# Another order of the MoE tail's tiles, an earlier router and scatter for batch 1, and rows for the scatter loaded by GpSimd

## The edit

- The tail takes batch 2's shared tiles first, then the sorted tiles of batch 1 and batch 2, and batch 1's shared tiles last. The last shared tiles add straight into the finished output row, with the down weights already multiplied by `gb` (`rescale`).
- Batch 1's router logits end within head 6, its routing runs in head 6 (parts 54 to 92), and its scatter in head 7 from part 4 to 58, where before the routing ran in head 7 from 18 to 60 and the scatter from 60 to 92.
- The scaled rows are made by ACT (`rl_scale`) instead of DVE, stored to DRAM (`norm_scratch`), and POOL loads them into the scatter's buffer itself (`scatter_load`); DVE's own scaling for the scatter is gone.
- Batch 2's router takes its logits from the split inputs of the shared tiles (`wr2`) and needs no transposes of its own.
- The last two blocks of attention skip the way of their sums through DRAM: `proj_last` multiplies `OZ` by the weights with one more column that carries the sum, and DVE divides when it adds. Half of batch 2's squares are taken within head 7.
- Sorted tiles are fetched 7 tiles ahead in 6 slots (before: 4 ahead, 4 slots). DVE evicts the down products times `gb` instead of ACT, into 7 slots, and SP stores them. POOL multiplies and adds the residual in groups of 4 tiles (`t_mul`, `t_add`) in the middle of the tail. POOL makes the low part of the down weights.

```diff
 def norm_jobs(b):
-    return [("norm", b, i) for i in range(NT)] + [("norm_root", b)]
+    return [("norm", b, i) for i in range(NT)]
 
 
 def rlog_jobs(b):
@@ -136,11 +137,18 @@
 
 
 def route_jobs(b, n):
-    return pairs([("choose", b)] * 20, n) + pairs([("count", b)] + [("place", b)] * 24, n)
+
+    choose = [("choose", b)] * 22
+    return (pairs(choose[:3], 3) + pairs(choose[3:16], n) + pairs(choose[16:19], 3) + pairs(choose[19:], 3)
+            + pairs([("count", b)] + [("place", b)] * 24, n))
 
 
 def scatter_jobs(b):
-    return [("scatter", b, i) for i in range(NT)]
+    return staged(NT, ("scatter_load", "rest", "scatter"), b)
+
+
+def total_jobs(b):
+    return [(name, b, g) for g in range(4) for name in ("t_mul", "t_add")]
...
+    projections += spread([("proj_even", i) for i in range(8, NT)], 7 * 96 + 44, 7 * 96 + 76)
+    projections += spread([("proj_last", i) for i in range(8, 12)], 7 * 96 + 82, 8 * 96)
+    projections.sort(key=lambda x: x[0])
     for bh in range(8):
         todo = [(max(at - 96 * bh, 0), j) for at, j in maxima if at < 96 * bh + 96]
         maxima = maxima[len(todo):]
-        for block in range(4 * bh - 1, 4 * bh + 3):
+        for block in range(4 * bh - 1, min(4 * bh + 3, 30)):
...
         if bh == 4:
-            todo += spread(norm_jobs(0), 78, 95)
+            todo += spread(norm_jobs(0) + [("norm_root", 0)], 78, 95)
         rl = rlog_jobs(0)
         if bh == 5:
             todo += spread(rl[:18], 30, 92)
         if bh == 6:
-            todo += [(30, ("load_w", NE)), (30, ("load_w", 0))] + spread(rl[18:42], 4, 92)
+            todo += [(30, ("load_w", NE)), (30, ("load_w", 0))] + spread(rl[18:], 4, 50) + spread(route_jobs(0, 2), 54, 92)
         if bh == 7:
-            todo += spread(rl[42:], 4, 16) + spread(route_jobs(0, 2), 18, 60) + spread(scatter_jobs(0), 60, 92)
-            todo += spread(split_jobs(NE), 4, 40)
+            todo += spread(norm_jobs(1)[:4], 74, 84) + spread(norm_jobs(1)[4:8], 86, 95.5)
+            todo += spread(scatter_jobs(0), 4, 58) + spread(split_jobs(NE), 46, 72)
...
-TILES = ([(None, i) for i in range(NT)] + [(0, i) for i in range(NTI)] + [(1, i) for i in range(NTI)]
-         + [(None, NT + i) for i in range(NT)])
+
+TILES = ([(None, NT + i) for i in range(NT)] + [(0, i) for i in range(NTI)] + [(1, i) for i in range(NTI)]
+         + [(None, i) for i in range(NT)])
 NTL = len(TILES)
 
 
 def tail_order():
 
-    norm = norm_jobs(1)
-    last = [[x for j, p in enumerate(proj_jobs(3, qb)) for x in (norm[4 * qb - 8 + j], p)] for qb in (2, 3)]
-    side = [(-2, 9, [("z_out", 7, 3)] + last[0]),
-            (0, 1, [("z_inv", 7, 3), ("z_back", 7, 3)]),
-            (3, 9, last[1] + norm[8:]),
-            (4, 2.5, [j for ex in range(NE) for j in split_jobs(ex)]),
-            (5, 2.5, rlog_jobs(1)),
-            (25, 1, route_jobs(1, 5) + scatter_jobs(1)),
+    norm = norm_jobs(1)[8:]
+    side = [(-3, 9, [("norm_root", 1)]),
+            (-2, 9, [("proj_last", 12 + i) for i in range(4)]),
+            (-2, 2, norm + [("norm_root", 2)]),
+            (0, 1, [("rl_mm", 1, i) for i in range(NT)]),
+            (0, 1.55, [j for ex in range(NE) for j in split_jobs(ex)]),
+            (2, 1, [("rescale", 0)]),
+            (10, 1, [("rescale", 1)]),
+            (17, 1, [("rescale", 2), ("rescale", 3)]),
+            (44, 1, total_jobs(0) + total_jobs(1)),
+            (17, 1, route_jobs(1, 4)),
+            (31, 3.6, scatter_jobs(1)),
             (NT + NTI + 3, 0.5, combine_jobs(0)),
-            (NT + 2 * NTI + 1, 1, combine_jobs(1))]
+            (NT + 2 * NTI + 3, 1, combine_jobs(1))]
...
+    rest = nxT[:, :, :].rearrange("p c n -> p (c n)")[:, 0:12 * D].rearrange("p (s d) -> p s d", d=D)
+    late = W[0][:, 1, 1, 2 * 768:2 * 768 + 2 * D].rearrange("p (s d) -> p s d", d=D)
+    xr = [xg[:, i, :] for i in range(4)] + [late[:, 0, :], late[:, 1, :]]
+    yr = [yo[:, i, :] for i in range(3)] + [rest[:, i, :] for i in range(4)]
+    w2g = y12[:, 0, :, :]
+    nx1 = [y12[:, 1 + i // 2, i % 2, :] for i in range(6)]
     wsh = KA0[:, 0:2 * 768].rearrange("p (c n) -> p c n", c=2)
     wsl = KB0[:, 0:2 * 768].rearrange("p (c n) -> p c n", c=2)
+    wol = W[0][0:65, 1, 1, 2 * 768:2 * 768 + 257]
...
-                w.wait_ge(sem("w_lo"), 3 * (k - 1))
+                w.wait_ge(sem("w_up"), 2 * (k - 1))
+                w.wait_ge(sem("w_down"), k - 1)
             if ex == NE:
                 keys_free(w)
                 w.wait_ge(sem("d_gbs"), 16)
-                sp.dma_start(gbt, gbd).then_inc(sem("d_gbl"), 16)
+                sp.dma_start(gbt, gbd).then_inc(sem("d_late"), 16)
+                sp.dma_start(wol, I["woL"]).then_inc(sem("d_late"), 16)
...
         def fetch(s):
+
+            g, i = TILES[s]
+            m = s - NT
+            experts_free(w)
+            keys_free(w)
+            pe_of(w, ("proj_last", NT - 1, 0))
+            if m >= NXR:
+                w.wait_ge(sem("tx"), s - NXR + 1)
+            if g is None:
+                for k in range(NNX):
+                    w.wait_ge(*kept(token(0, NT - 1 - k)))
+                src = nrm[0, i]
+            else:
+                for r in range(NSX):
+                    w.wait_ge(sem(f"d_sx{r}"), 32 * scattered(g, r))
+                w.wait_ge(sem("d_zero"), 16 * 26)
+                src = xbuf[g][i * P:i * P + P, :]
+            sp.dma_start(xr[m % NXR], src).then_inc(sem(f"d_xr{m % NXR}"), 16)
+
+        def store(s):
             g, i = TILES[s]
             if g is None:
+                if s >= NT:
+                    w.wait_ge(sem("ys"), nth[s] + 1)
+                    sp.dma_start(tokens(out, 0)[:, i, :], X2[:, i, :]).then_inc(sem("d_out"), 16)
                 return
-            q = s % NXG
-            experts_free(w)
-            if s >= NXG:
-                w.wait_ge(sem("tx"), s - NXG + 1)
-            for r in range(NSX):
-                w.wait_ge(sem(f"d_sx{r}"), 32 * scattered(g, r))
-            w.wait_ge(sem("d_zero"), 16 * 26)
-            sp.dma_start(xg[:, q, :], xbuf[g][i * P:i * P + P, :]).then_inc(sem(f"d_xg{q}"), 16)
-
-        def gather(n):
-            b, i, s = n // NT, n % NT, n % NG
-            experts_free(w)
-            for r in range(NSX):
-                w.wait_ge(sem(f"d_sx{r}"), 32 * scattered(1, r))
-            if n >= NG:
-                added(w, n - NG)
-            w.wait_ge(sem(f"d_spill{b}"), 16)
-            sp.dma_start(xo[:, s, :], tokens(x1d, b)[:, i, :]).then_inc(sem(f"d_xo{s}"), 16)
+            r = nth[s] % NYO
+            w.wait_ge(sem("yo"), nth[s] + 1)
+            sp.dma_start(ybuf[g][i * P:i * P + P, :], yr[r]).then_inc(sem(f"d_y{r}"), 16)
+
+        def rescale(k):
+            if k == 0:
+                experts_free(w)
+                sp.dma_start(w2g, I["wexp"].rearrange("e (c p) n -> e p c n", p=P)[NE][:, :, 512:768]).then_inc(
+                    sem("d_w2"), 16)
 
         def finish(n):
             b, i = n // NT, n % NT
-            added(w, n)
-            sp.dma_start(tokens(out, b)[:, i, :], X2[:, n, :]).then_inc(sem("d_out"), 16)
+            if b:
+                w.wait_ge(sem("comb"), n + 1)
+                sp.dma_start(tokens(out, 1)[:, i, :], X2[:, n, :]).then_inc(sem("d_out"), 16)
...
         for s in range(-2, NTL + 2):
-            if 2 <= s + 4 < NTL:
-                fetch(s + 4)
+            if 0 <= s - 2 < NTL:
+                store(s - 2)
+            if NT <= s + 7 < NTL:
+                fetch(s + 7)
             run(work, TAIL[s])
...
+            if block == 31:
+                pe_of(w, ("proj_last", 11, 0))
+            elif block:
                 w.wait_ge(sem("on"), block)
             act.activation(OZ[:, :], PS[0:65, 4, :], ACT.Copy).then_inc(sem("o"), 1)
 
         def norm(b, i):
             n = b * NT + i
-            out_of(w, ("proj", 2 * b + 1, i, 0))
-            pe_of(w, ("rl_turn", 0, NT - 1, 0) if b else ("nx_turn", 1, NT - 1, 0))
+            out_of(w, ("proj_last", i, 0) if n >= NB * NT - 8 else ("proj", 2 * b + 1, i, 0))
+            w.wait_ge(sem("d_zero"), 16 * 26)
+            if b:
+                pe_of(w, ("rl_mm", 0, NT - 1, 0))
             if n:
                 w.wait_ge(sem("norm"), n)
-            act.activation(nx[:, 0, :], X2[:, n, :], ACT.Square, accum_out=ssq2[:, n:n + 1]).then_inc(sem("norm"), 1)
-
-        def norm_root(b):
-            ts = slice(b * NT, b * NT + NT)
-            w.wait_ge(sem("norm"), NT * (b + 1))
-            w.wait_ge(sem("nx"), NT * (b + 1))
+            act.activation(zero, X2[:, n, :], ACT.Square, accum_out=ssq2[:, n:n + 1]).then_inc(sem("norm"), 1)
+
+        def norm_root(g):
+            ts = root_tiles[g]
+            w.wait_ge(sem("norm"), ts.stop)
+            w.wait_ge(sem("nx"), NT if g == 0 else 2 * NT)
             act.activation(rs2[:, ts], ssq2[:, ts], ACT.Sqrt, bias=eps[:, 1:2], scale=1.0 / D).then_inc(sem("norm_r"), 1)
+
+        def rl_scale(b, i):
+            n = token(b, i)
```

(256 more changed lines are left out.)

129 lines of the change are left out of this document (62 added, 67 removed), and 2 rows, old and new, of the table READERS.

## The program it belongs to

```python
nx = rmsnorm(X, g1)                                     # latent attention, 4 heads of 64
scores = einsum('bhsd,btd->bhst', Q, Kc) / sqrt(64)
out = einsum('bhst,btd->bhsd', softmax(scores), Vc)
X = X + out.reshape(B, S, d) @ Wo.T
nx = rmsnorm(X, g2)                                     # mixture of experts, 8 experts, top 2
rw = softmax(nx @ Wr.T + expert_bias)
topw = softmax(top_k(rw, 2))
shared = (silu(nx @ sW1.T) * (nx @ sW3.T)) @ sW2.T
specialist = sum over the two chosen experts of topw * swiglu_e(nx)
x = x + gb * (X + shared + specialist)
```

## The kernel as it stood

| what | value |
|---|---|
| median of 3 runs | 1416.15 us (1414.89 to 1416.22) |
| profiled execution, own time | 1411.52 us |
| its span | 1409.6 us |
| PE busy | 1259.5 us (89%) |
| DVE busy | 1086.3 us (77%) |
| ACT busy | 909.9 us (65%) |
| POOL busy | 347.9 us (25%) |
| chain that ended last | PE 65%, DVE 13%, ACT 8%, POOL 5%, issue 4%, DMA 3% |

### Its profile

How to read it: one execution, slowest core, us unless ns; L and a number is a source line. 1 busy time by engine, 2 the same in 40 slices (tenths; PEclk the granted TensorE clock), 3 DMA queues, 4 the chain that set the end, 5 groups by cost and what they waited for, 6 DMA issues and landing times.

```text
span 1409.6 us, 18784 instructions
## 1 busy us (share of the span) xinstructions
PE 1259.5 (89%) x5896; PEld 897.9 (64%) x5896; DVE 1086.3 (77%) x2316; ACT 909.9 (65%) x1490; POOL 347.9 (25%) x381
## 2 busy tenths in 40 slices
PE   3975768999999999999989999999876899999994
PEld 2433545666666666767756767765544787887783
DVE  4867758988988878888978988989744857547688
ACT  2645756767878667767797776776637746555551
POOL 0056421112211112111112111111272001723346
PEclk9988879999999999999999999999988999999998
DMA  5001027000000000000000001000020423556644
GB/s 202 8 1 60 1 113 245 9 5 5 8 4 9 4 5 5 8 5 5 8 4 5 9 5 61 5 5 31 19 90 23 150 75 110 195 154 184 180 127 147
DMA packets 61377, 80.71 MB, mean 57 GB/s; under 512 B 12002, under 2 KB 51682, under 8 KB 61026
## 3 DMA queue, kind: packets, MB, share of 16 engines
q1 hardware_dynamic: 36384, 46.81, 10.1%
q0 software_dynamic: 10752, 21.18, 5.3%
q10 hardware_dynamic: 14146, 11.52, 2.5%
HBM read 41.79 MB, written 37.62 MB: 56 GB/s over the span
## 4 chain that ended last, share of the span: by engine, by line
PE 65%; DVE 13%; ACT 8%; POOL 5%; issue 4%; DMA 3%; ACTq 1%; POOLq 0%; SPq 0%; DVEq 0%
PE PS L1823 8%; PE PS L1752 7%; PE PS L1755 7%; PE PS L1769 7%; PE PS L1720 7%; PE PS L1772 7%; PE PS L1770 7%; DVE mx L1162 4%; PE PS L1849 4%; DVE PL L1192 3%; POOL xbuf L1544 2%; PE PS L1706 2%; POOL y L1556 2%; PE PS L1733 1%; PE PS L1807 1%
## 5 line engine op out<-in xcount | busy, mean ns | idle before, releaser
L784 ACT ACTIVATE PT<-PS 128x1024 f32<-128x1024 f32 x256 | 262.5, 1025 | 195.8 <-PE PS L1755 195.4
L1162 DVE TENSOR_REDUCE mx<-PS 128x1 f32<-128x512 f32 x512 | 344.2, 683 | 42.5 <-PE PS L1720 41.1
L1192 DVE TENSOR_TENSOR PL<-PT,PH 128x512 fp32r<-128x512 f32 x512 | 359.1, 708 | 16.5 <-ACT PH L787 15.8
L787 ACT ACTIVATE PH<-PT 128x1024 fp32r<-128x1024 f32 x256 | 271.5, 1061 | 8.1
L1769 PE MATMUL PS<-PH,VH 128*65 128x512 f32 x512 | 214.4, 419 | 2.1 <-ACT OZ L796 2.1
L1772 PE MATMUL PS<-PL,VH 128*65 128x512 f32 x512 | 204.0, 399 | 9.5 <-DVE PL L1192 9.5
L1770 PE MATMUL PS<-PH,VL 128*65 128x512 f32 x512 | 203.0, 396 | 0.0
L1720 PE MATMUL PS<-KA,Q 128*128 128x512 f32 x384 | 153.9, 411 | 11.4 <-DVE mx L1162 7.3
L1752 PE MATMUL PS<-Q,KA 128*128 128x512 f32 x384 | 129.5, 419 | 3.1 <-DMA Q<-mT 3.1
L1755 PE MATMUL PS<-Q,KB 65*128 65x512 f32 x384 | 122.3, 400 | 0.0
L1772 PEld LDWEIGHTS PS<-PL,VH 128*65 128x65 f32 x512 | 70.0, 137 | 61.8 <-DVE PL L1192 13.4
(11 more groups left out here) (244 smaller groups left out, 2485.3 us busy)
## 6 DMA issues: line engine op xcount, KB each, us to landing
xbuf<-xT SPq DMA_DIRECT2D x26, 384.0 KB, 4.4
xg<-xbuf SPq DMA_DIRECT2D x78, 128.0 KB
ybuf<-yo ACTq DMA_DIRECT2D x78, 128.0 KB
nxT<-in_wexp SPq DMA_DIRECT2D x9, 768.0 KB, 4.1
x<-in_x SPq DMA_DIRECT2D x8, 512.0 KB, 12.5
x_scratch<-x SPq DMA_DIRECT2D x2, 2048.0 KB, 7.3
Z<-z_scratch POOLq DMA_DIRECT2D x32, 128.0 KB, 3.1
nxT<-x_scratch SPq DMA_DIRECT2D x32, 128.0 KB
```

The costliest lines, as they stand in the source:

```text
L784: act.activation(PT[:, gs % 4, :], PS[:, bk:bk + 2, :].rearrange("p a n -> p (a n)"), ACT.Exp, scale=0.125).then_inc(sem("pt"), 1)
L787: act.activation(PH[:, gs % 4, :], PT[:, gs % 4, :], ACT.Copy).then_inc(sem("pt_h"), 1)
L1162: dve.tensor_reduce(mx[:, qb % 2, i, c:c + 1], PS[:, k, :], AX, ALU.max).then_inc(sem("dve_out"), 1)
L1192: dve.tensor_tensor(PL[:, gs % 4, cols], PT[:, gs % 4, cols], phf[:, gs % 4, cols], ALU.subtract).then_inc(sem("pl"), 1)
```

## A guess before measuring

PE was taken to bound the kernel where nothing else stops it, with POOL's scatter delaying it in the last head. Gains 14 + 11 + 4 + 7 = 36 us take 1416 to 1380 us, range 1354 to 1402.

## On the chip

Slower: a run takes 3.7% more time than it did.

| | before | after |
|---|---|---|
| median | 1416.11 us (8 runs, 1412.73 to 1419.79) | 1468.86 us (8 runs, 1464.44 to 1470.42) |
| ratio | | 1.0371, 95% interval 1.0355 to 1.0387 |
| span of the profiled execution | 1409.6 us | 1467.3 us |
| last copy of attention's output (`OZ`) begins | 1061.4 us | 1087.4 us |
| first sorted tile's up product | 1129.3 us | 1149.6 us |

The account below looks back on a forecast made before the run.

Parts of the forecast that it names:

- The last attention head gets back 14 of the 19 us it loses: Last attention head: spreading batch 1's scatter over 54 of 96 parts, not 32, takes back 14 of 19.1 us lost.
- The handover from attention to the tail: Between attention and tail, 1058 to 1130 us: direct projection, earlier norms and slower weight splits take back 11 of 18.6 us.
- Fetching further ahead: In the tail, 1270 to 1350 us: fetching seven tiles ahead instead of four takes back 4 of 4.7 us idle.
- The end: After PE all but stops, 18.6 us before the last result: residual moved ahead and less DVE work take back 7 us.
- The way to slower: Loop and middle tail: POOL falls behind, late z or pair stops DVE, then PE; about 1434 us, slower given 0.07.

## Afterwards

### Why the prediction was wrong

The main cause of the slowdown is POOL's queue. In the changed kernel GpSimd loads the scatter's rows itself, two tiles ahead into three slots, and so waits before each load until the scatter that it has just issued has landed: a tile of tokens takes 5.1 us where it took 2.5. Exchanging two names in the job order, so that rows are loaded one tile ahead, and nothing else, took the time from 1468.9 to 1423.8 us. That one step is 45 of the 53 us, or 42 when each time is set against the runs of the kernel before beside it: batch 2's last scatter began 44 us sooner, attention's last copy 15.5 us sooner, and a wait of PE of 24.4 us was gone.

Taken away one after the other, three things made up 93 us. The first two stand in POOL's queue; of the third, 21 us do:

| step | time | difference |
|---|---|---|
| the changed kernel | 1468.9 us | |
| rows loaded one tile ahead, not two | 1423.8 us | -45 |
| and half of the residual moved behind the first gathers | 1404.6 us | -19 |
| and batch 1's router and scatter in their old places | 1375.5 us | -29 |

The kernel before took 1416.1 us, or 1413.6 in the runs beside the last three steps. So what is left of the change is worth 38 us. The shares hold in this order of steps; they need not be the same in another.

The profiled executions, cut into four stretches (us), show where the time went. "Relieved" is the kernel of the last line above:

| stretch | before | changed | relieved | forecast gain | gain when relieved |
|---|---|---|---|---|---|
| start to attention's last copy | 1061.4 | 1087.4 | 1044.1 | 14 | 17.3 |
| to the first sorted tile's product | 67.9 | 62.2 | 62.5 | 11 | 5.4 |
| to the last down product | 265.2 | 301.3 | 251.1 | 4 | 14.1 |
| to the end | 15.1 | 16.4 | 16.1 | 7 | -1.0 |

Point by point:

- *The last attention head gets back 14 of the 19 us it loses, since the scatter is spread over 54 parts from its start instead of 32 near its end.* This is the step that failed first. The 16 row loads added to POOL were priced at nothing, and so was the wait for a landing in front of each. One load takes 0.57 us of POOL's time, and here 2.0 us of waiting on top. From 960 to 1060 us PE was busy 70.25 us against 79.63, and attention's last copy began at 1087.4 us instead of 1061.4. Of these 26 us, 12 were lost in the last head itself, which took 130.0 us instead of 118.2; with the rows loaded one tile ahead it took 113.3, less than before.
- *The router's sooner place.* The forecast gave it no term and looked at the last head alone. The other 14 of the 26 us were lost before that head began: the last copy of the head in front of it, where the logits and the routing now stand, began at 957.4 us against 943.2, and from 850 to 950 us PE was busy 92.97 us against 98.73. In part this is moved work, as the last head has less to do. With the router, the scatter and the shared weights' split in their old places this copy began at 944.2 us.
- *The scatter's place.* With the loads one tile ahead and half of the residual moved, the sooner places still cost 29 us, 21 of them by the scatter's place. From part 4 to 58 of the head's 96 the scatter shares POOL's queue with the sums of three blocks that go through DRAM, and DVE stood 11.6 us at once for one of them; since the last two blocks no longer go that way, a scatter from part 60 to 92 meets one. In the old kernel, where DVE makes the rows and all blocks go through DRAM, the sooner places were 0.4% faster. So they cost only beside the rest of the change; whether the row loads on POOL or the last two blocks' shorter way makes them costly was not parted.
- *The handover from attention to the tail gives 11 us.* Right in kind, too large: from attention's last copy to the first sorted tile's product it took 67.9 us before and 62.2 after, 5.7 us less, even in the slow kernel.
- *Fetching further ahead gives 4 us.* The waits of PE for a fetch, 4.2 us in three pieces before, are gone except for the one of 24.4 us, which is no fetch's fault but the scatter's. From the first sorted tile's product to the last down product the tail took 265.2 us before and 301.3 after; less the two long waits of 51.9 us that is 249.4, so 16 us were gained there where 4 were forecast. What the 12 more consist of was not taken apart.
- *The end gives 7 us, since POOL and DVE have less to do there.* Missed: from the last down product to the end it took 15.1 us before, 16.4 after, and 16.1 in the relieved kernel. Without the residual's adds a tile's two gathers took POOL 2.5 us instead of 3.1, but they ran later against PE: the last gather began 8.3 us after the last down product, where it had been 5.8. In the new order the jobs of this combine start two steps later (97 instead of 95), which goes with it; no run changed that alone.
- *The way to slower: POOL falls behind, a block's late sums or a late pair of gathered rows stop DVE and then PE, with about 1434 us.* This is what happened, mechanism and order: a block's late sums stopped DVE for 17.4 us and PE for 16.3 in the loop, the late pair stopped PE for 27.5 us at the first combine. It was given 7% and 25 us of cost in the last head and the tail; the loop ended 26 us later and the tail's sorted part took 36 us longer. The residual held POOL for 61 us ahead of the first gather. From the adds of 0.76 us a tile before, 64 tile operations (a product and an add for 32 tiles) make an estimate of 49 us; with the residual left out the 27.5 us wait was gone and the kernel took 1438.2 us.

That the relieved kernel gains 38 us, close to the 36 of the forecast, is luck: three of the four terms are off by about half or more, and the largest came with batch 1's router and scatter in their old places and not with the move that the forecast counted on. The mistake was to add entries to POOL's queue without a price. What counts is the order of that queue in two stretches, and what each entry waits for.

### What to carry to other kernels

Before an engine that issues DMAs gets a load added to its order, write down for each entry which landing it waits for: with a ring of three slots and loads two ahead, each load waits for the scatter issued right before it. A wait that is moved from one engine's order to another's has to be priced again by what stands behind it there. Work that is moved sooner has to be priced where it lands. An engine busy a quarter of the span can set the time if a result that PE needs, by way of a third engine, stands behind a long job in its order; put the first consumer's job ahead of bulk work that is needed only later. The Trainium skill, "DMA: Bandwidth & Descriptors", section "SWDGE vs HWDGE vs iDMA", says that a plain transfer is best issued from SP or ACT and an irregular one from GpSimd; the row loads here are plain, but no run here issued them from SP.

### What the runs showed of the hardware

In the tail a long wait of PE cost a little more than its length. In the kernel after, the granted clock was 0.57 in 1250 to 1265 us, where PE ran nothing, and 0.50, the lower of the clock's two levels (1.2 GHz), in 1325 to 1340 us. The first two tiles after the second wait, in the chain:

```profile
1339.72 0.66 PE PS L1950 x2
1340.39 2.56 PE PS L1966 x6
...
1344.58 0.22 PE PS L1950 x2
1344.80 1.38 PE PS L1966 x6
...
1347.11 0.22 PE PS L1950 x2
```

The six up products of the first tile after the wait took 2.56 us instead of 1.38. The whole tile, from its transposes to the next tile's, took 4.9 us, and the next one was back at 2.5. So the low clock added about 2.3 us to a wait of 27.5, and in the tail the waits themselves, and not the clock, made most of the loss.
